# An eight-core attention and expert block: the next scores issued ahead of the transposed probabilities, and weight cuts one chunk earlier

## The chip, the cores and the metric

One Trainium2 chip, eight cores, one launch. Each core works on 128 of the 1024 tokens and reads all weights itself; no core speaks to another. The time is that of the slowest core in device microseconds, and lower is better. PE is TensorE, DVE is VectorE, ACT is ScalarE, POOL is GpSimd, SP is the engine that issues nearly all loads.

## The reference

```
x = x + LN(attn(LN(x)))                 # x: 4 x 256 x 512
x = x + LN(ffn(LN(x)))

attn: q = h Wq^T (32 heads of 128)      # 8 groups of 4 heads
      k, v = (h Wdown^T) Wup^T          # 8 key and value heads
      softmax(causal(q k^T / sqrt 128)) v, then Wo^T
ffn:  silu(g) * u shared expert of 512, plus 16 experts of 128,
      top 2 by softmax of the router, combined with their weights
LN: minus mean, over sqrt(var + 1e-5), no scale
```

## The kernel before, in words

Everything is written out by hand: each engine has one program, in order, and semaphores tie them together. An engine that waits holds up all that stands behind it in its program.

**Weights.** All of them come as "chunks" of 128 x 2048 fp32 (1 MB; the down projections of the experts are half of that). A matrix product in full fp32 accuracy is made of three fast ones: a weight chunk is **cut** into a high part (`cut_hi`, a copy by ACT, L820) and the rest (`cut_lo` = raw - high, by DVE, L595). A cut goes by pieces of half a chunk (128 x 1024). ACT and DVE both walk one list, `PIECES`; DVE's piece waits for ACT's (`hi_done`), PE waits for DVE's (`cut_done`). `STREAM` is the order of the chunks: q0, lat, q1, k, v, q2, q3, o0, q4, o1, q5, o2, q6, o3, q7, o4, o5, o6, o7, gu0, gu1, gu2, dn0, gu3, dn1, ... Raw chunks lie in 6 slots: SP loads chunk c once chunk c - 6 has been cut. Two chunks, the up projections k and v, are used whole, without a cut; the slot of each is free only when PE is through with it. Cut chunks lie in 5 slots.

**Attention.** Eight groups of four heads, i = 0 to 7, in the loop at L502 on PE. `queries(g)` makes the queries of group g (12 matmuls into psQ), ACT copies them out (`q_out`), PE turns them (`turn_queries`, 4 transposes into psX), ACT copies them out again (`q_turn_out`, the tile q_turned), and `scores(g)` multiplies them with the keys (L430 and L431). DVE adds the mask and takes maxima (`row_max`), ACT takes exponentials (`exponentials`), DVE divides (`normalise_probs`), PE turns the probabilities (`turn_probs`, L444 to L446, into psT), ACT and DVE split them (`pT_high`, `pT_low`), and `attend` multiplies with the values (L461 to L466). `o_high` and `o_low` split its result, and `project` (12 matmuls for a group, 3 for each head, into psW, L318 to L322) adds it to the output. The first two groups come with extra work (`late_keys`, `values`), the projections lag by two groups: `PROJECTED[i]` says which groups are projected before and behind `attend(i)`.

**What each engine does in iteration i.** PE: turn_probs(i), two heads of a projection, scores(i+1), attend(i), queries(i+2), the other heads, turn_queries(i+2). ACT: pT_high(i), two cuts, exponentials(i+1), o_high(i), q_out(i+2), the other cuts, q_turn_out(i+2). DVE: pT_low(i), row_max(i+1), two cuts, normalise_probs(i+1), o_low(i), the other cuts. The list `TO_CUT` says how far the cuts have come at the end of each iteration: 2, then six times 4, then 2 pieces.

**Then** statistics of the attention's output and two normalisations (DVE and POOL; PE is kept busy by 46 dummy matmuls, `keep_warm`), the router, and ten pairs of experts (gate_up, silu, turn_hidden, down), with cuts again between the steps.

Of the kernel before, what the change touches and what calls it, by code (L numbers as in the profile page):

```python
# [22 lines left out]
P = 128  # L23
# [4 lines left out]
B, S, HID = 4, 256, 512  # L28
OWN, BLOCK = 128, 64
CH = HID // P  # L30
NG, HPG, D = 8, 4, 128
LAT = 64
UPC = 2
# [7 lines left out]
QUARTER = 512  # L41
RAW_SLOTS, CUT_SLOTS = 6, 5
# [23 lines left out]
STREAM = weight_stream()  # L66
AT = {what: c for c, what in enumerate(STREAM)}


def quarters(c):  # L70
    return 2 if STREAM[c][0] == "dn" else 4
# [6 lines left out]
def piece_quarters(c):  # L78
    return 1 if c < BY_QUARTERS else 2
# [3 lines left out]
WHOLE = ("k", "v")  # L83
CUT = [c for c, (what, _) in enumerate(STREAM) if what not in WHOLE]
# [10 lines left out]

TO_CUT = [("q", i + 3) for i in range(NG - 3)] + [("o", NG - 3), ("o", NG - 1), ("gu", 0)]
FFN_TO_CUT = [("gu", 3)] + [("dn", u) for u in range(1, PAIRS - 2)] + [("dn", PAIRS - 1)] * 2
WARM_START, WARM_FIRST, WARM_MIDDLE = 9, 15, 23  # L100

# [1 line left out]
def build_program(nc, x, mask_in, w_q, w_lat, w_k, w_v, w_o, w_gate, w_gu, w_dn, out):  # L103
    dram = {"q": w_q, "o": w_o, "gu": w_gu, "dn": w_dn, "lat": w_lat, "k": w_k, "v": w_v}

    with ExitStack() as top:
        def sem(name):
            return top.enter_context(nc.semaphore(name))
# [12 lines left out]
        def free():  # L121
            stages.pop().close()
# [26 lines left out]
        neg_half = sb("neg_half", [P, 1])  # L149
        waiter = sb("waiter", [P, 2])  # L150
        mask = sb("mask", [P, P + S])
        x_own, xn_own = sb("x_own", [P, HID]), sb("xn_own", [P, HID])
        xT_hi, xT_lo = cut_pair("xT", [P, CH, S])
        bn = sb("bn", [P, 5, 6])
        mean_var = sb("mean_var", [P, 5, 2])
# [15 lines left out]
        sb, cut_pair = allocators(ExitStack())  # L171

        lat = sb("lat", [P, 2, 2 * UPC, S])[:, :, 0:UPC, :]
        x_other, xn_other = sb("x_other", [P, HID]), sb("xn_other", [P, HID])
        free()

        sb, cut_pair = allocators(ExitStack())
# [3 lines left out]
        probs = sb("probs", [P, 2, P + S])  # L181
        k_t = sb("k_t", [P, NG, S])
        v_hi, v_lo = cut_pair("v", [P, KT, NG * D])
        free()

        sb, cut_pair = allocators(ExitStack())
        x1 = sb("x1", [P, HID])
        x1T = sb("x1T", [P, CH, OWN])
        y_mid = sb("y_mid", [P, HID])
        silu = sb("silu", [P, 2, 2 * INTER])  # L190
        hid = sb("hid", [P, 2, 2 * INTER])
        hid_hi, hid_lo = cut_pair("hid", [P, 2, 2 * OWN])
# [6 lines left out]
        gate_landed = sem("gate_landed")  # L199
        first_landed = [[sem(f"first_landed{c}_{q}") for q in range(4)] for c in range(BY_QUARTERS)]  # L200
        raw_landed = [sem(f"raw_landed{i}") for i in range(RAW_SLOTS)]
        out_stored = sem("out_stored")
        const_step, consts_ready = sem("const_step"), sem("consts_ready")
        hi_done, cut_done = sem("hi_done"), sem("cut_done")
# [21 lines left out]
        def landed(c, q):  # L226

            if c < len(first_landed):
                return first_landed[c][q], 16
            slot = c % RAW_SLOTS  # L230
            return raw_landed[slot], 16 * (c // RAW_SLOTS + (slot >= len(first_landed)))

        def used_up(c):

            what, i = STREAM[c]
            return {"q": (q_mm, i + 1), "lat": (lat_mm, 4), "k": (k_mm, NG), "v": (v_mm, 4), "o": (w_mm, i + 1),
                    "gu": (gu_mm, i + 1), "dn": (d_mm, i + 1)}[what]

        def is_cut(c, q):
            return cut_done, PIECE_AT[c, q] + 1  # L240

        def raw_piece(c, q):
            return raw[c % RAW_SLOTS][:, q * QUARTER:(q + piece_quarters(c)) * QUARTER]

        def cut_piece(slots, c, q):
            return slots[RING_AT[c] % CUT_SLOTS][:, q * QUARTER:(q + piece_quarters(c)) * QUARTER]
# [12 lines left out]
        @block.sync  # L259
        def _(sp):  # L260
            def chunk(c):

                before = c - RAW_SLOTS
                if before >= 0 and STREAM[before][0] in WHOLE:
                    sp.wait_ge(*used_up(before))
                elif before >= 0:
                    sp.wait_ge(cut_done, sum(k <= before for k, _ in PIECES))
                what, i = STREAM[c]
                cols = quarters(c) * QUARTER
                slot = c % RAW_SLOTS  # L270
                sp.dma_start(raw[slot][:, 0:cols], dram[what][i]).then_inc(raw_landed[slot], 16)

            sp.dma_start(x_in[0][:], x[0:P]).then_inc(x_landed[0], 16)
            for c in range(len(first_landed)):
                for q in range(4):
                    at = slice(q * QUARTER, (q + 1) * QUARTER)
                    sp.dma_start(raw[c][:, at], dram[STREAM[c][0]][0][:, at]).then_inc(first_landed[c][q], 16)  # L277
                    if c == 0 and q == 0:
                        sp.dma_start(x_in[1][:], x[P:2 * P]).then_inc(x_landed[1], 16)
            for c in range(len(first_landed), len(STREAM)):  # L280
                chunk(c)
                if c == AT["k", 0]:
                    sp.dma_start(mask[:], mask_in).then_inc(mask_landed, 16)
                if c == RAW_SLOTS:
                    sp.dma_start(w_g[:], w_gate.rearrange("p (c e) -> p c e", c=CH)).then_inc(gate_landed, 16)

            sp.wait_ge(y_added, 1)
            sp.dma_start(out[:, 0:HID // 2], xn[0][:, 0:HID // 2]).then_inc(out_stored, 16)
            sp.wait_ge(out_stored, 32)

        @block.gpsimd
# [17 lines left out]
        def _(pe):  # L309
# [18 lines left out]
                slot = RING_AT[c] % CUT_SLOTS  # L328
                return cut_hi[slot][:, cols], cut_lo[slot][:, cols]

            def whole(c, cols):

                pe.wait_ge(*landed(c, 0))
                return raw[c % RAW_SLOTS][:, cols]

            def keep_warm(n):

# [52 lines left out]
            def keys(g, bank):  # L390
                for c in range(UPC):
                    at = c * NG * D + g * D
                    mm = nc.tensor.matmul(bank, whole(AT["k", 0], slice(at, at + D)), lat[:, 0, c, :],
                                          start=c == 0, stop=c == UPC - 1)
                mm.then_inc(k_mm, 1)

# [13 lines left out]
            def values(n):  # L410

                t, half = n % 2, n // 2
                if n >= 2:

                    pe.wait_ge(v_lo_done, n)
                for c in range(UPC):
                    at = c * NG * D + half * QUARTER
                    mm = nc.tensor.matmul(bank_v[n], lat[:, 1, c, t * P:(t + 1) * P],  # L418
                                          whole(AT["v", 0], slice(at, at + QUARTER)), start=c == 0, stop=c == UPC - 1)
                mm.then_inc(v_mm, 1)  # L420

            def scores(g):
# [11 lines left out]
            def turn_probs(g):  # L434


                pe.wait_ge(prob_done, 4 * g + 4)
                if g:
                    pe.wait_ge(pT_lo_done, g)
                else:  # L440
                    pe.wait_ge(k_done, 4)
                for pair in range(2):
                    to = pair * P
                    nc.tensor.transpose(psT[:, 0, to:to + P], probs[:, pair, 0:P], ident[:])  # L444
                    nc.tensor.transpose(psT[:, 0, 2 * P + to:3 * P + to], probs[:, pair, P:2 * P], ident[:])
                    mm = nc.tensor.transpose(psT[:, 1, to:to + P], probs[:, pair, 2 * P:3 * P], ident[:])  # L446
                mm.then_inc(pT_mm, 1)
# [21 lines left out]
            def project(g, heads):  # L469

                pe.wait_ge(o_hi_done, g + 1)
                if g == 0:

                    pe.wait_ge(v_lo_done, 4)
                mm = three_each(psW[:], [(o_hi[g % 3][:, h, :], o_lo[g % 3][:, h, :],
                                          weights(AT["o", g], slice(h * QUARTER, (h + 1) * QUARTER))) for h in heads],
                                (o_lo_done, g + 1), g == 0 and 0 in heads, g == NG - 1 and HPG - 1 in heads)
                if HPG - 1 in heads:
                    mm.then_inc(w_mm, 1)
# [21 lines left out]

            for i in range(NG):  # L502
                before, behind = PROJECTED[i]
                turn_probs(i)
                if i < 2:
                    late_keys(2 * i + 4)
                for g in before:
                    project(g, (0, 1))
                if i + 1 < NG:
                    scores(i + 1)  # L510
                attend(i)
                if i + 2 < NG:
                    queries(i + 2)
                if i < 2:
                    values(i + 2)
                for g in behind:
                    project(g, (2, 3) if g in before else range(HPG))
                if i + 2 < NG:
                    turn_queries(i + 2)
            project(NG - 1, range(HPG))  # L520
# [66 lines left out]
        def _(dve):  # L587
# [106 lines left out]
            for i in range(NG):  # L694
# [8 lines left out]
                if i < 2:  # L703
                    v_low(i + 2)
                cut(todo - min(2, todo))
            cut(2)

            n_router = [NE]

# [99 lines left out]
            dve.wait_ge(rstd_done, Y + 1)  # L809
            for half in range(2):  # L810
                at = slice(half * HID // 2, (half + 1) * HID // 2)
                nc.vector.scalar_tensor_tensor(out=xn[0][:, at], in0=y_mid[:, at], scalar=rstd[:, Y:Y + 1], in1=x1[:, at],
                                               op0=ALU.mult, op1=ALU.add).then_inc(y_added, 1)

        @block.scalar
        def _(act):
# [95 lines left out]
            for i in range(NG):  # L912
# [12 lines left out]
                cut(todo - min(2, todo))  # L925
                if i + 2 < NG:
                    q_turn_out(i + 2)
            cut(4)

            def silu_gate(u):  # L930
                act.wait_ge(gu_mm, u + 1)
# [28 lines left out]
                cut(todo - ahead)  # L960

            act.wait_ge(y_added, 2)
            act.dma_start(out[:, HID // 2:], xn[0][:, HID // 2:]).then_inc(out_stored, 16)


# [72 lines left out]
```

## Time and profile before

| | |
|---|---|
| median of 3 runs | 167.72 us (167.14 to 168.81) |
| profiled execution | 166.74 us |
| its span, slowest core | 164.9 us (cores: 163.5 to 164.9) |
| PE busy | 154.1 us, 93% |
| DVE busy | 134.3 us, 81% |
| ACT busy | 113.9 us, 69% |
| PE clock granted | 0.991 to 0.999 of full speed on all cores |
| read from memory | 36.4 MB per core, 222 GB/s over the span |

The profiled execution took 166.74 us, of which the span from the first to the last instruction is 164.9; 1.8 us lie around it. Rows give a start in us from the span's start, then a duration in us. Durations of a single matmul (0.4 us for 512 columns) reach beyond the start of the next one, as matmuls overlap: what one costs is the distance of the starts. "x4" is four instructions merged into one row.

### The profile page before, as it was taken

How to read it: one execution, taken by the hardware profiler on the slowest of the kernel's cores; microseconds unless marked ns; L12 is line 12 of the kernel's file. 1: busy time of each engine (PE TensorE's matmuls, PEld its weight loads, DVE VectorE, ACT ScalarE, POOL GpSimd, SP SyncE). 2: the span in 40 equal slices, each digit the busy share in tenths (PEclk: the TensorE clock that was granted, in tenths of full speed). 3: DMA queues.
4: the chain of work that ended last, by engine and by line, in shares of the span. 5: the costliest groups of instructions: out<-in, count | busy, mean ns of one | idle time of the engine just before them, and what ended most of it. 6: DMA issues, size and time to landing. Idle time of an engine off the chain costs nothing.

```text
span 164.9 us, 2403 instructions; the slowest of 8 cores (163.5 to 164.9 us)
## 1 busy us (share of the span) xinstructions
PE 154.1 (93%) x794; PEld 125.7 (76%) x794; DVE 134.3 (81%) x316; ACT 113.9 (69%) x211; POOL 3.5 (2%) x12
## 2 busy tenths in 40 slices
PE   6978898999999999999999999999999999999970
PEld 6866786678686688888888887897877878888750
DVE  2568481469769699989899899988799999999934
ACT  3245672799777889888898988963456777777500
POOL 1110000000000000000000000011000000000001
PEclk9999999999999999999999999999999999999997
DMA  6899999980015399999999946581277489995001
GB/s 117 119 320 277 307 326 348 326 318 22 4 32 223 95 280 272 316 342 334 310 348 385 355 154 250 153 313 51 81 300 211 179 337 226 314 303 216 2 0 64
DMA packets 7355, 36.81 MB, mean 223 GB/s; under 512 B 944, under 2 KB 1328, under 8 KB 3888
## 3 DMA queue, kind: packets, MB, share of 16 engines
q1 hardware_dynamic: 7200, 36.54, 68.8%
q8 instruction: 6, 0.10, 0.3%
q10 hardware_dynamic: 144, 0.13, 0.2%
q14 instruction: 5, 0.04, 0.1%
HBM read 36.41 MB, written 0.26 MB: 222 GB/s over the span
## 4 chain that ended last, share of the span: by engine, by line
PE 59%; DVE 22%; DMA 6%; ACT 4%; issue 4%; SPq 3%; POOL 1%; DVEq 0%; ACTq 0%
DVE cut_lo L595 13%; DMA raw<-w_lat 6%; PE psQ L318 4%; PE psQ L322 4%; PE psQ L319 4%; PE psS L431 4%; PE psS L318 3%; PE psS L319 3%; PE psS L322 3%; PE psW L418 3%; SPq L277 3%; ACT cut_hi L820 2%; PE psO L322 2%; PE psO L318 2%; PE psO L319 2%
## 5 line engine op out<-in xcount | busy, mean ns | idle before, releaser
L595 DVE TENSOR_TENSOR cut_lo<-raw,cut_hi 128x1024 fp32r<-128x1024 f32 (+1 forms) x68 | 76.4, 1156 | 7.0 <-ACT cut_hi L820 6.7
L820 ACT ACTIVATE cut_hi<-raw 128x1024 fp32r<-128x1024 f32 (+1 forms) x68 | 65.2, 1005 | 4.3 <-DMA raw<-w_q 2.7
L874 ACT ACTIVATE probs<-probs,nmax 128x128 f32<-128x128 f32 (+1 forms) x32 | 14.2, 445 | 3.2 <-DVE nmax L651 3.0
L318 PE MATMUL psS<-cut_hi,xT_hi 128*128 128x512 f32 x40 | 16.1, 402 | 0.2 <-ACT xT_hi L820 0.2
L319 PE MATMUL psS<-cut_lo,xT_hi 128*128 128x512 f32 x40 | 15.8, 395 | 0.0
L322 PE MATMUL psS<-cut_hi,xT_lo 128*128 128x512 f32 x40 | 15.5, 395 | 0.0
L339 PE MATMUL psX<-ident 128*128 128x128 f32 x94 | 13.0, 305 | 1.6 <-POOL ident L296 1.6
L318 PE MATMUL psQ<-cut_hi,xT_hi 128*128 128x512 f32 x32 | 13.0, 405 | 1.2 <-DVE cut_lo L595 1.2
L339 PEld LDWEIGHTS psX<-ident 128*128 128x128 f32 x94 | 12.6, 218 | 1.7 <-POOL ident L296 1.6
L318 PE MATMUL psW<-cut_hi,o_hi 128*128 128x512 f32 x32 | 13.1, 411 | 0.4 <-issue 0.4
L322 PE MATMUL psQ<-cut_hi,xT_lo 128*128 128x512 f32 x32 | 12.7, 396 | 0.0
L319 PE MATMUL psW<-cut_lo,o_hi 128*128 128x512 f32 x32 | 12.6, 395 | 0.0
L319 PE MATMUL psQ<-cut_lo,xT_hi 128*128 128x512 f32 x32 | 12.6, 394 | 0.0
L820 ACT ACTIVATE hid_hi<-psT 128x256 fp32r<-128x256 f32 x10 | 3.9, 385 | 10.3 <-PE psT L559 10.3
L647 DVE CUSTOM_DVE_ANT_0 probs<-psS,mask 128x128 f32<-128x128 f32 (+1 forms) x32 | 9.6, 352 | 0.6 <-issue 0.6
L322 PE MATMUL psW<-cut_hi,o_lo 128*128 128x512 f32 x32 | 9.7, 396 | 0.0
L431 PE MATMUL psS<-k_t,q_turned 128*128 128x256 f32 x32 | 9.6, 380 | 0.0
L318 PEld LDWEIGHTS psS<-cut_hi,xT_hi 128*128 128x128 f32 x40 | 7.5, 188 | 2.1 <-ACT xT_hi L820 0.4
L322 PEld LDWEIGHTS psS<-cut_hi,xT_lo 128*128 128x128 f32 x40 | 7.5, 187 | 1.9
L319 PEld LDWEIGHTS psS<-cut_lo,xT_hi 128*128 128x128 f32 x40 | 7.5, 188 | 1.7
L318 PE MATMUL psO<-cut_hi,hid_hi 128*128 128x512 f32 x20 | 8.7, 433 | 0.0
L318 PEld LDWEIGHTS psQ<-cut_hi,xT_hi 128*128 128x128 f32 x32 | 6.0, 188 | 3.0 <-DVE cut_lo L595 1.4
(146 smaller groups left out, 291.6 us busy)
## 6 DMA issues: line engine op xcount, KB each, us to landing
raw<-w_gu SPq DMA_DIRECT2D x10, 1024.0 KB, 6.8
raw<-w_o SPq DMA_DIRECT2D x8, 1024.0 KB, 14.0
raw<-w_q SPq DMA_DIRECT2D x7, 1024.0 KB, 15.4
raw<-w_dn SPq DMA_DIRECT2D x10, 512.0 KB, 5.9
raw<-w_q SPq DMA_DIRECT2D x4, 256.0 KB, 8.3
raw<-w_lat SPq DMA_DIRECT2D x4, 256.0 KB, 8.9
raw<-w_k SPq DMA_DIRECT2D x1, 1024.0 KB, 15.4
raw<-w_v SPq DMA_DIRECT2D x1, 1024.0 KB, 16.8
```

Of the source, the lines that this page charges most:

```text
L277: sp.dma_start(raw[c][:, at], dram[STREAM[c][0]][0][:, at]).then_inc(first_landed[c][q], 16)
L318: nc.tensor.matmul(dst, hi_l, hi_r, start=start and n == 0, stop=False)
L319: nc.tensor.matmul(dst, hi_l, lo_r, start=False, stop=False)
L322: mm = nc.tensor.matmul(dst, lo_l, hi_r, start=False, stop=stop and n == len(pairs) - 1)
L339: nc.tensor.matmul(psX[:, 0:P], ident[:], ident[:], start=True, stop=True)
L418: mm = nc.tensor.matmul(bank_v[n], lat[:, 1, c, t * P:(t + 1) * P], whole(AT["v", 0], slice(at, at + QUARTER)), start=c == 0, stop=c == UP ...
L431: nc.tensor.matmul(psS[:, pair, LATE], q_turned[:, 1, heads, :], k_t[:, g, :], start=True, stop=True).then_inc(score_mm, 1)
L595: nc.vector.tensor_tensor(cut_piece(cut_lo, c, q), raw_piece(c, q), fp(cut_piece(cut_hi, c, q)), ALU.subtract).then_inc(cut_done, 1)
L647: nc.vector.tensor_tensor_reduce(out=probs[:, pair, cols], in0=psS[:, pair, cols], in1=mask[:, cols], scale=float(D) ** -0.5, scalar=-3e38 ...
L820: return nc.scalar.activation(dst, src, ACT.Copy)
L874: nc.scalar.activation(p, p, ACT.Exp, bias=nmax[:, i:i + 1], accum_out=rsum[:, i:i + 1]).then_inc(exp_done, 1)
```

## The change

Four things.

1. **PE.** `scores(i+1)` is issued first in iteration i, ahead of `turn_probs(i)`, and no longer behind the projection. Where a group is projected in two parts, three heads stand ahead of `attend(i)` and one behind it, in place of two and two (in iteration 7 two and two remain).
2. **Cuts.** `TO_CUT` is shifted by one chunk: 4 pieces in every iteration. ACT and DVE cut two pieces more in iteration 0, so that they are one chunk ahead from there on. DVE has 44 pieces behind it when it begins the statistics of the attention, where it had 42, and ACT cuts 4 + 3 pieces there where it cut 2 + 6. At pair 0 of the experts no cut is left.
3. **Buffers.** k and v get buffers of their own (`w_k_raw`, `w_v_raw`). The ring of 6 raw slots holds cut chunks alone, numbered by `RING_AT`: q3 and o0 load at once, without a wait, and no load waits for the keys or values to be used. The router's weights are issued behind q2.
4. **Memory.** `xn_own` moves into a region that is used again later, and the result goes to the new `y_out`.

```diff
-TO_CUT = [("q", i + 3) for i in range(NG - 3)] + [("o", NG - 3), ("o", NG - 1), ("gu", 0)]
+TO_CUT = [("o", i) for i in range(NG - 3)] + [("o", NG - 2), ("gu", 0), ("gu", 2)]
...
+        w_whole = {what: sb(f"w_{what}_raw", [P, 4 * QUARTER]) for what in WHOLE}
...
+        y_out = sb("y_out", [P, HID])
...
             def chunk(c):
 
-                before = c - RAW_SLOTS
-                if before >= 0 and STREAM[before][0] in WHOLE:
-                    sp.wait_ge(*used_up(before))
-                elif before >= 0:
-                    sp.wait_ge(cut_done, sum(k <= before for k, _ in PIECES))
                 what, i = STREAM[c]
+                if what in WHOLE:
+                    sp.dma_start(w_whole[what][:], dram[what][i]).then_inc(whole_landed[what], 16)
+                    return
+                slot, before = RING_AT[c] % RAW_SLOTS, RING_AT[c] - RAW_SLOTS
+                if before >= 0:
+                    sp.wait_ge(cut_done, sum(k <= CUT[before] for k, _ in PIECES))
                 cols = quarters(c) * QUARTER
-                slot = c % RAW_SLOTS
                 sp.dma_start(raw[slot][:, 0:cols], dram[what][i]).then_inc(raw_landed[slot], 16)
...
             for i in range(NG):
                 before, behind = PROJECTED[i]
+                ahead = 3 if i + 1 < NG else 2
+                if i + 1 < NG:
+                    scores(i + 1)
                 turn_probs(i)
                 if i < 2:
                     late_keys(2 * i + 4)
                 for g in before:
-                    project(g, (0, 1))
-                if i + 1 < NG:
-                    scores(i + 1)
+                    project(g, range(ahead))
                 attend(i)
                 if i + 2 < NG:
                     queries(i + 2)
                 if i < 2:
                     values(i + 2)
                 for g in behind:
-                    project(g, (2, 3) if g in before else range(HPG))
+                    project(g, range(ahead, HPG) if g in before else range(HPG))
                 if i + 2 < NG:
                     turn_queries(i + 2)
...
-            cut(2)        # DVE, ahead of the statistics
...
-            cut(4)        # ACT, behind the loop
+            cut(1)
```

## Rows read from the trace of the kernel before

**Rows 1.** The page: the chain that ended last, by engine.

```profile
PE 59%; DVE 22%; DMA 6%; ACT 4%; issue 4%; SPq 3%; POOL 1%; DVEq 0%; ACTq 0%
```

**Rows 2.** Busy time by windows: PE, PEld, DVE, ACT, POOL, granted clock, DMA.

```profile
64.20:73.20 9.00, 9.00 (x50) 7.65 (x49) 8.48 (x22) 7.88 (x17) 0.00 (x0) 1.00 1.03 330
113.70:124.00 10.30, 10.16 (x47) 7.80 (x48) 9.20 (x21) 5.45 (x10) 0.00 (x0) 1.00 0.39 153
```

**Rows 3.** Timeline of PE, iteration 4 (starts 73.22) to iteration 5 (82.25).

```profile
73.22 0.27 PE L444 MATMUL psT<-ident,probs 128*128 128x128 f32 x1
...
73.80 0.48 PE L318 MATMUL psW<-cut_hi,o_hi 128*128 128x512 f32 x1
...
75.28 0.38 PE L430 MATMUL psS<-k_t,q_turned 128*128 128x128 f32 x2
...
76.40 0.58 PE L461 MATMUL psO<-pT_hi,v_hi 128*128 128x512 f32 x1
...
80.42 0.40 PE L318 MATMUL psW<-cut_hi,o_hi 128*128 128x512 f32 x1
...
81.82 0.60 PE L374 MATMUL psX<-ident,q_sb 128*128 128x128 f32 x4
82.25 0.27 PE L444 MATMUL psT<-ident,probs 128*128 128x128 f32 x1
```

**Rows 4.** Timeline of ACT in the same iteration.

```profile
74.52 0.82 ACT L820 ACTIVATE pT_hi<-psT 128x768 fp32r<-128x768 f32 x1
...
77.83 0.40 ACT L874 ACTIVATE probs<-probs,nmax 128x128 f32<-128x128 f32 x1 [0.60 <-DVE nmax L651]
...
79.60 0.58 ACT L820 ACTIVATE o_hi<-psO 128x512 fp32r<-128x512 f32 x1
80.68 0.60 ACT L820 ACTIVATE q_sb<-psQ 128x512 f32<-128x512 f32 x1 [0.51 <-PE psQ L322]
81.18 2.00 ACT L820 ACTIVATE cut_hi<-raw 128x1024 fp32r<-128x1024 f32 x2
83.07 0.59 ACT L820 ACTIVATE q_turned<-psX 128x512 f32<-128x512 f32 x1
```

**Rows 5.** Timeline of PE, the turned queries of groups 1 and 3, scores(3).

```profile
34.50 0.60 PE L374 MATMUL psX<-ident,q_sb 128*128 128x128 f32 x4
...
53.86 0.60 PE L374 MATMUL psX<-ident,q_sb 128*128 128x128 f32 x4
...
57.09 0.49 PE L430 MATMUL psS<-k_t,q_turned 128*128 128x128 f32 x2
```

**Rows 6.** Timeline of ACT, their copies out of psX.

```profile
35.19 0.59 ACT L820 ACTIVATE q_turned<-psX 128x512 f32<-128x512 f32 x1
...
56.45 0.59 ACT L820 ACTIVATE q_turned<-psX 128x512 f32<-128x512 f32 x1
```

**Rows 7.** Timeline of DVE, iterations 4, 6 and the end of 7.

```profile
75.51 0.95 DVE L617 TENSOR_TENSOR pT_lo<-psT,pT_hi 128x768 fp32r<-128x768 f32 x1
...
93.57 0.95 DVE L617 TENSOR_TENSOR pT_lo<-psT,pT_hi 128x768 fp32r<-128x768 f32 x1
...
105.77 2.35 DVE L595 TENSOR_TENSOR cut_lo<-raw,cut_hi 128x1024 fp32r<-128x1024 f32 x2
108.04 0.69 DVE L599 BATCH_NORM_STATS2 bn<-psW 128x6 f32<-128x512 f32 x1
```

**Rows 8.** Waits of the SP queue: total us, times, longest.

```profile
SPq L271 <- PE psQ L393: 23.2, 1, 23.2
```

**Rows 9.** The page: GB/s in 40 slices of 4.12 us.

```profile
GB/s 117 119 320 277 307 326 348 326 318 22 4 32 223 95 280 272 316 342 334 310 348 385 355 154 250 153 313 51 81 300 211 179 337 226 314 303 216 2 0 64
```

**Rows 10.** The chain in order of time: the load that the start waits for.

```profile
6.69 10.21 DMA raw<-w_lat
```

**Rows 11.** Timeline of PE, dummy matmuls at the start.

```profile
1.56 4.21 PE L339 MATMUL psX<-ident 128*128 128x128 f32 x18 [1.56 <-POOL ident L296]
...
6.54 3.51 PE L339 MATMUL psX<-ident 128*128 128x128 f32 x30
```

More of the change, by code:

```diff
@@ L151, in build_program @@
         mask = sb("mask", [P, P + S])
-        x_own, xn_own = sb("x_own", [P, HID]), sb("xn_own", [P, HID])
+        x_own = sb("x_own", [P, HID])
         xT_hi, xT_lo = cut_pair("xT", [P, CH, S])
@@ L173, in build_program @@
         lat = sb("lat", [P, 2, 2 * UPC, S])[:, :, 0:UPC, :]
-        x_other, xn_other = sb("x_other", [P, HID]), sb("xn_other", [P, HID])
+        x_other, xn_other, xn_own = (sb(n, [P, HID]) for n in ("x_other", "xn_other", "xn_own"))
         free()
@@ L201, in build_program @@
         raw_landed = [sem(f"raw_landed{i}") for i in range(RAW_SLOTS)]
+        whole_landed = {what: sem(f"{what}_landed") for what in WHOLE}
         out_stored = sem("out_stored")
@@ L229, in landed @@
                 return first_landed[c][q], 16
-            slot = c % RAW_SLOTS
-            return raw_landed[slot], 16 * (c // RAW_SLOTS + (slot >= len(first_landed)))
+            n = RING_AT[c]
+            slot = n % RAW_SLOTS
+            return raw_landed[slot], 16 * (n // RAW_SLOTS + (slot >= len(first_landed)))
         def used_up(c):
             what, i = STREAM[c]
-            return {"q": (q_mm, i + 1), "lat": (lat_mm, 4), "k": (k_mm, NG), "v": (v_mm, 4), "o": (w_mm, i + 1),
+            return {"q": (q_mm, i + 1), "lat": (lat_mm, 4), "o": (w_mm, i + 1),
                     "gu": (gu_mm, i + 1), "dn": (d_mm, i + 1)}[what]
@@ L242, in raw_piece @@
         def raw_piece(c, q):
-            return raw[c % RAW_SLOTS][:, q * QUARTER:(q + piece_quarters(c)) * QUARTER]
+            return raw[RING_AT[c] % RAW_SLOTS][:, q * QUARTER:(q + piece_quarters(c)) * QUARTER]
         def cut_piece(slots, c, q):
@@ L261, in chunk @@
             def chunk(c):
-                before = c - RAW_SLOTS
-                if before >= 0 and STREAM[before][0] in WHOLE:
-                    sp.wait_ge(*used_up(before))
-                elif before >= 0:
-                    sp.wait_ge(cut_done, sum(k <= before for k, _ in PIECES))
-                what, i = STREAM[c]
+                what, i = STREAM[c]
+                if what in WHOLE:
[4 more added lines that the diff above has]
+                    sp.wait_ge(cut_done, sum(k <= CUT[before] for k, _ in PIECES))
                 cols = quarters(c) * QUARTER
-                slot = c % RAW_SLOTS
                 sp.dma_start(raw[slot][:, 0:cols], dram[what][i]).then_inc(raw_landed[slot], 16)
@@ L283, in _ @@
                     sp.dma_start(mask[:], mask_in).then_inc(mask_landed, 16)
-                if c == RAW_SLOTS:
+                if c == AT["q", 2]:
                     sp.dma_start(w_g[:], w_gate.rearrange("p (c e) -> p c e", c=CH)).then_inc(gate_landed, 16)
             sp.wait_ge(y_added, 1)
-            sp.dma_start(out[:, 0:HID // 2], xn[0][:, 0:HID // 2]).then_inc(out_stored, 16)
+            sp.dma_start(out[:, 0:HID // 2], y_out[:, 0:HID // 2]).then_inc(out_stored, 16)
             sp.wait_ge(out_stored, 32)
@@ L329, in weights, with whole @@
                 return cut_hi[slot][:, cols], cut_lo[slot][:, cols]
-            def whole(c, cols):
-                pe.wait_ge(*landed(c, 0))
-                return raw[c % RAW_SLOTS][:, cols]
+            def whole(what, cols):
+                pe.wait_ge(whole_landed[what], 16)
+                return w_whole[what][:, cols]
             def keep_warm(n):
@@ L392, in keys @@
                     at = c * NG * D + g * D
-                    mm = nc.tensor.matmul(bank, whole(AT["k", 0], slice(at, at + D)), lat[:, 0, c, :],
+                    mm = nc.tensor.matmul(bank, whole("k", slice(at, at + D)), lat[:, 0, c, :],
                                           start=c == 0, stop=c == UPC - 1)
@@ L418, in values @@
                     mm = nc.tensor.matmul(bank_v[n], lat[:, 1, c, t * P:(t + 1) * P],
-                                          whole(AT["v", 0], slice(at, at + QUARTER)), start=c == 0, stop=c == UPC - 1)
+                                          whole("v", slice(at, at + QUARTER)), start=c == 0, stop=c == UPC - 1)
                 mm.then_inc(v_mm, 1)
@@ L811, in _ @@
                 at = slice(half * HID // 2, (half + 1) * HID // 2)
-                nc.vector.scalar_tensor_tensor(out=xn[0][:, at], in0=y_mid[:, at], scalar=rstd[:, Y:Y + 1], in1=x1[:, at],
+                nc.vector.scalar_tensor_tensor(out=y_out[:, at], in0=y_mid[:, at], scalar=rstd[:, Y:Y + 1], in1=x1[:, at],
                                                op0=ALU.mult, op1=ALU.add).then_inc(y_added, 1)
@@ L962, in _ @@
             act.wait_ge(y_added, 2)
-            act.dma_start(out[:, HID // 2:], xn[0][:, HID // 2:]).then_inc(out_stored, 16)
+            act.dma_start(out[:, HID // 2:], y_out[:, HID // 2:]).then_inc(out_stored, 16)
 def owned_blocks(half):
```

## The prediction, made before the changed kernel had run

> **What bounds the kernel now.** I read the busy time by windows first. In the attention loop PE is busy 9.00 of 9.00 us while DVE has 8.48 and ACT 7.88 [rows 2]; the same holds for the two iterations behind it. So the loop runs at the pace of PE's own instructions. The chain of waits gives DVE 22% [rows 1], most of it between 90 and 124 us, but that is a tie: DVE reaches the statistics of the attention at 108.04 without a gap [rows 7], and PE's last projection ends there too. Among the experts PE again has 10.16 of 10.30 us [rows 2]. Then the timelines, for one question: scores(i+1) is to stand directly behind turn_queries(i+1). When are the turned queries ready for it? They need ACT's copy q_turned, and ACT's program has two cuts between q_out and that copy.
>
> **PE's own period.** From turn_probs to turn_probs it is 82.25 - 73.22 = 9.03 us [rows 3]: turn_probs 0.58, two heads of a projection 1.48, scores 1.12, attend and queries together 4.02 (76.40 to 80.42), two heads 1.40, turn_queries 0.43. The order changes none of these costs; the change can only add or remove waits, and there is hardly a wait to remove.
>
> **Moved scores, iterations with one cut pair ahead of the copy (scores 4 to 7).** In the trace queries end at 80.42 on PE; ACT takes q_out at 80.68, cuts from 81.18 and begins q_turned at 83.07, which ends at 83.66 [rows 4]. PE has finished turn_queries at 82.25 [rows 3], so the copy is 1.4 us late already now, and nobody waits, since turn_probs and two heads (0.58 + 1.48) stand between. Those 2.06 us are the cover, and the change takes it away. From the end of queries to the next scores it is then 83.66 - 80.42 + 0.1 for the handover = 3.34 us, whatever PE does there. The 0.1 has one near row: scores(3) started at 57.09, 0.05 behind a copy that ended at 57.04 [rows 5, 6]; I take 0.1 and keep 0.05 to 0.3. PE's work in that stretch shrinks to one head and turn_queries, 0.70 + 0.43, so about 2.2 us of it are idle. The rest of the iteration is scores 1.12, turn_probs 0.58, three heads 1.5 x 1.48 = 2.22, attend and queries 4.02: 7.94. New period 7.94 + 3.34 = **11.28 us**, in place of 9.03.
>
> Does ACT keep up with that, or could it be early? With scores at t = 0, turn_probs ends at 1.70, pT_high starts at about 2.0 and takes 0.82 [rows 4], pT_low starts at 2.95. From pT_low to the exponentials it is 77.83 - 75.51 = 2.32, so 5.27; to o_high 79.60 - 77.83 = 1.77, so 7.04, free by 7.6. q_out can start 0.26 behind the end of queries, at 8.20. ACT is waiting there by 0.6 us, so the cuts can't be earlier than q_out, and q_turned can't be earlier either: they are behind q_out in one in-order program. The three heads (to 3.92) more than cover pT_high and pT_low (to 3.85), so attend adds no wait. Probabilities are needed at the next turn_probs, long after they are ready.
>
> **The first three.** scores(1): the copy ends at 35.78 and PE is free at 34.50 + 0.44 = 34.94 [rows 5, 6]: +0.95 with the handover. scores(3): values(3) delays v_high, then come two cuts and the copy, which ends at 57.04; PE was free of turn_queries at 53.86 + 0.44 = 54.30. The trace shows scores(3) released by just that copy, 2.8 us later, with turn_probs and a projection in between [rows 5, 6]. Moved ahead, it waits +2.84. scores(2): iteration 0 had no cuts behind q_out, with the new TO_CUT it has two, so it becomes like scores(3): +2.84. Together **+6.6 us** at the start of iteration 2.
>
> **The sum of the loop.** Iteration 2 started at 54.30, iteration 6 at 82.25 + 9.03 = 91.28: 36.98 us for four. Four new periods are 45.12: **+8.15**. (Iteration 2 held 0.9 us of small waits, which go.)
>
> **The end of attention.** Between pT_low(6) and the statistics DVE has the same list before and after: 8 pieces, since the cut(2) behind the loop is now in iteration 7. It took 108.04 - 93.57 = 14.47 without a gap [rows 7]. Now pT_low(6) starts 2.95 behind scores(7): 17.42 from the start of iteration 6, where it was 108.04 - 91.28 = 16.76: **+0.65**. PE's own work there (16.4 us and a wait for pT_low(7)) ends just ahead.
>
> **The cuts one chunk earlier.** Two DVE pieces are 108.04 - 105.77 = 2.27 us [rows 7]. They leave pair 0 of the experts and go to iteration 0. In iteration 0 their price is in scores(2) above. Among the experts DVE is relieved of 2.27 us, but PE had only 0.14 us of gaps there [rows 2], so I count **-0.15**, between 0 and -0.3.
>
> **k and v buffers.** SP waited 23.2 us for the keys to be used [rows 8], and the bandwidth falls to 22, 4 and 32 GB/s meanwhile [rows 9]. This goes, but no engine waited for a weight after 25 us, so it is worth 0. At the start it might cost: q3 and o0 are queued earlier while the latent weights are awaited, to 16.90 [rows 10]. By 16.5 us the queue had moved (117 + 119 + 320 + 277) x 4.12 = 3.4 MB [rows 9], of which 2.5 MB stand up to and with the latent weights; so 4 MB queued behind them (q1, k, v, q2) pushed in 0.9 MB. Two more, added at the end, push in 0 to 0.45 MB, 0 to 1.4 us at 320 GB/s. I take 0. The Trainium skill ("DMA: Bandwidth & Descriptors", section Queues, rings and completion order) says that each DMA engine takes descriptors in ring order but that a later one may finish its write first; by that the push is small too. y_out and xn_own change no instruction's size: 0.
>
> **Sum.** 0.95 + 2.84 + 2.84 + 8.15 + 0.65 - 0.15 = **+15.3 us**: the profiled execution would go from 166.74 to 182.0. That execution lay 1.0 below the median of the runs, so against the median: 167.72 + 15.3 = **183.0 us**.
>
> **Rivals.**
>
> Faster: DVE is what ends last from 90 us on, as the chain says [rows 1], and the two cuts that leave the experts come off the path. Price -2.27 us, 165.4 us. It decides only if the six or seven waits for q_turned together stay under 2.3 us, 0.35 each, and if DVE, not PE, was late at pair 1. Against it: the copy ends 1.4 and 2.7 us behind PE already in the trace [rows 3 to 6], and PE's windows are full. 3%.
>
> No change: ACT's copy comes in time for a reason that I don't see, or the waits are taken out of slack between the engines. Then the cuts' -0.15 and little else, 167.6 us. PE's full windows leave no slack. 2%.
>
> The clock: waits of 2.2 to 2.9 us, seven of them, may cost PE's clock. In the windows shown PE waits for 0.14 us at most in all, at a granted clock of 1.00 [rows 2]. A slow stretch has a row: at the start 18 dummy matmuls took 4.21 us, 0.23 each, later 30 took 3.51, 0.117 each [rows 11]; 9 of the slow ones lose 1.0 us. If each of the six longer waits costs one such stretch: +6, 189 us. 8%. The Trainium skill ("TensorE: Matmul & The Clock Gate", section HAM oscillation — how this bites in real kernels) describes kernels whose repeated waits put the engine back to half its clock in every round; that is this rival, and no row here shows it, because PE hardly waited.
>
> The start: the earlier loads delay the latent weights by 1.4 us, on top of the forecast: 184.4 us. 12%. It lies in the range.
>
> **How the numbers follow.** Forecast 75%, start 12%, clock 8%, faster 3%, no change 2%. Bounds of the forecast: handover 0.05 to 0.3 in seven places (-0.35 to +1.4); the first three and the tail by half a microsecond each way; the median of a few runs by 1 us either way. So 180.0 to 188.0, which leaves out the clock, faster and no change, some 13%, and a little of the forecast. About 1% is what a measurement of this kernel can tell from no change. Faster by over 1%: 0.03; within 1%: 0.02; slower: 0.95.
>
> **What the profile after would show.** Right: L430 of PE with six waits of about 2 to 2.9 us, released by ACT q_turned, and one of 0.9; iterations 3 to 6 apart by 11.3 us; DVE idle ahead of pT_lo and of the second cut pair, ACT idle ahead of pT_hi by near 2 us; ACT's order q_sb, two cuts, q_turned unchanged; the bandwidth no longer at 4 GB/s between 37 and 50 us; experts as long as before from the statistics to the end (56.9 us of span behind 108.04). Wrong: a period of 9 us with L430 started right behind L374; or L430 waiting less because ACT's two cuts were over before queries; or matmuls of 512 columns 0.47 apart, which would be the clock. What would make the number wrong with the mechanism right is a copy that is held up by something more than the two cuts, for instance exponentials that end behind the end of queries: ACT's slack there is 0.6 us only.

## Result and the profile after

The changed kernel takes 189.49 us in the median of 4 runs (189.01 to 189.98), the kernel before 167.43 us beside it: ratio 1.133, 95% interval 1.128 to 1.138. It is slower, as forecast, but 22 us slower and not 15: the forecast was 183.0 us with a range of 180.0 to 188.0, and the time lies outside it. The profiled execution took 189.47 us, its slowest core (3) 187.7 us of span. Medians here and in the table of experiments are over all executions, while ratios leave out those in which one die ran longer at a lower clock or which took over 1.5% more than the fastest of the same kernel (in e1 two of ten, 171.58 and 185.94 us).

The page first. The row of the granted clock is new: in the page of before it was 9 in every slice but the last. The four rows are PE, clock and GB/s by 40 slices (of 4.69 us now), and the chain by engine, which answers to [rows 1].

```profile
PE   6989989896797796996978969989999999999990
...
PEclk9999999999699699699996996999999999999996
...
GB/s 95 203 395 299 304 349 325 316 356 288 229 141 105 162 180 150 227 73 224 224 103 199 147 112 217 12 140 295 237 113 224 112 7 360 268 302 296 2 0 56
...
PE 70%; ACT 11%; DVE 9%; DMA 5%; issue 4%; SPq 1%; DVEq 0%; ACTq 0%
```

PE has holes all through the loop, ACT went from 4% to 11% of the chain and DVE fell from 22% to 9%. The load gap of [rows 9] is gone, which helped nothing.

**The waits.** PE's waits by releaser, with total us, times and the longest. The first line is the same on all eight cores, to the tenth.

```profile
PE psS L434 <- ACT q_turned L824: 12.8, 7, 2.6
PE psX L343 <- POOL ident L300: 1.6, 1, 1.6
PE psQ L322 <- DVE cut_lo L600: 0.7, 1, 0.7
PE psO L470 <- DVE pT_lo L622: 0.6, 1, 0.6
```

Seven waits of L434, the first matmul of scores, for the copy of the turned queries: the mechanism that was forecast. One is of 0.7 us, two of 2.6 and four of 1.7. Next an iteration at full clock, on PE and then on ACT, core 3; it answers to [rows 3] and [rows 4].

```profile
87.99 0.49 PE L434 MATMUL psS<-k_t,q_turned 128*128 128x128 f32 x2 [1.72 <-ACT q_turned L824]
...
89.40 0.27 PE L448 MATMUL psT<-ident,probs 128*128 128x128 f32 x1
...
89.98 0.48 PE L322 MATMUL psW<-cut_hi,o_hi 128*128 128x512 f32 x1
...
92.17 0.40 PE L465 MATMUL psO<-pT_hi,v_hi 128*128 128x512 f32 x1
...
96.00 0.40 PE L322 MATMUL psW<-cut_hi,o_hi 128*128 128x512 f32 x1
96.91 0.66 PE L378 MATMUL psX<-ident,q_sb 128*128 128x128 f32 x4
99.28 0.73 PE L434 MATMUL psS<-k_t,q_turned 128*128 128x128 f32 x2 [1.72 <-ACT q_turned L824]
```

```profile
90.26 0.82 ACT L824 ACTIVATE pT_hi<-psT 128x768 fp32r<-128x768 f32 x1 [2.32 <-PE psT L450]
...
96.26 0.60 ACT L824 ACTIVATE q_sb<-psQ 128x512 f32<-128x512 f32 x1 [0.48 <-PE psQ L326]
96.75 2.00 ACT L824 ACTIVATE cut_hi<-raw 128x1024 fp32r<-128x1024 f32 x2
98.64 0.59 ACT L824 ACTIVATE q_turned<-psX 128x512 f32<-128x512 f32 x1
```

From scores to scores it is 99.28 - 87.99 = 11.29 us (forecast 11.28; before 9.03). Queries end at 96.00, the copy ends at 99.23, scores start 0.05 later: 3.28 us from the end of the queries (forecast 3.34). ACT waits 2.32 us for the turned probabilities and 0.48 for the queries, so it has time to spare in every iteration and still delivers the copy late, as two cuts stand ahead of it (e2 below puts them behind it).

**The clock.** Windows of core 3: columns as in [rows 2]; the granted clock is the third number from the end.

```profile
45.50:48.00 2.50, 0.00 (x0) 0.00 (x0) 2.22 (x4) 2.50 (x4) 0.00 (x0) 1.00 1.00 351
48.50:51.30 2.80, 2.80 (x11) 2.33 (x10) 0.46 (x1) 0.00 (x0) 0.00 (x0) 0.50 0.52 155
53.00:59.00 6.00, 6.00 (x26) 4.17 (x24) 5.36 (x19) 5.20 (x13) 0.00 (x0) 1.00 0.14 36
62.90:65.00 2.10, 2.10 (x7) 1.66 (x7) 0.31 (x1) 0.00 (x0) 0.00 (x0) 0.50 0.18 35
66.00:72.00 6.00, 6.00 (x29) 4.87 (x28) 5.09 (x18) 5.06 (x13) 0.00 (x0) 1.00 0.39 119
```

In the first window PE waits, still at a granted clock of 1.00 (2.4 GHz). In the second it does the scores and most of turn_probs at 0.50 (1.2 GHz), and in the third it runs at 1.00 again. The last two windows show the same for the next scores. The same instructions show it one by one: from the first matmul of scores to the first of turn_probs it is 1.41 us with the clock whole (87.99 to 89.40 above) and 2.62 with it halved (core 3, iteration 1):

```profile
48.05 0.69 PE L434 MATMUL psS<-k_t,q_turned 128*128 128x128 f32 x2 [2.61 <-ACT q_turned L824]
48.53 1.06 PE L435 MATMUL psS<-k_t,q_turned 128*128 128x256 f32 x2
49.39 0.63 PE L434 MATMUL psS<-k_t,q_turned 128*128 128x128 f32 x2
49.81 1.06 PE L435 MATMUL psS<-k_t,q_turned 128*128 128x256 f32 x2
50.67 0.42 PE L448 MATMUL psT<-ident,probs 128*128 128x128 f32 x1
```

The starts of L434 on two cores give the price. Core 1: 34.48, 47.05, 59.64, 70.93, 82.24, 95.18, 106.49. Core 3: 35.46, 48.05, 62.30, 75.03, 87.99, 99.28, 112.25. An iteration with values in it takes 12.57 to 12.59 us undisturbed and 14.25 with a stretch at half clock; a later one 11.29 undisturbed and 12.73 to 12.97 with one. From scores(7) to the statistics it is 17.58 on the undisturbed cores (4 and 5) and 18.8 to 19.3 on the six with one. So one such stretch costs 1.2 to 1.7 us (on core 7 one was longer and cost 2.9). Core 3 had five, core 1 two, and their spans are 187.7 and 182.3. Which waits were followed by one differs from core to core, and the mean clock of a core differs from run to run.

**The end.** DVE of core 3, the last pT_low but one and the start of the statistics; it answers to [rows 7].

```profile
116.62 0.96 DVE L622 TENSOR_TENSOR pT_lo<-psT,pT_hi 128x768 fp32r<-128x768 f32 x1 [3.46 <-ACT pT_hi L824]
...
128.82 2.35 DVE L600 TENSOR_TENSOR cut_lo<-raw,cut_hi 128x1024 fp32r<-128x1024 f32 x2
131.09 0.69 DVE L604 BATCH_NORM_STATS2 bn<-psW 128x6 f32<-128x512 f32 x1
```

14.47 us lie between, exactly as before, and from the statistics to the end of the span 56.6 us, where it was 56.9.

### The profile page after: what moved, and what is told of

It is laid out like the page before. It is cut to its first block, busy times and chain, and to the rows that moved or that the text cites. A ratio compares the mean times of both kernels' runs of the same rounds, so it can differ in the third digit from the quotient of the medians.

```text
span 187.7 us, 2406 instructions; the slowest of 8 cores (182.3 to 187.7 us)
## 1 busy us (share of the span) xinstructions
PE 165.1 (88%) x794; PEld 132.3 (70%) x794; DVE 135.5 (72%) x316; ACT 114.2 (61%) x211; POOL 4.0 (2%) x12
## 4 chain that ended last, share of the span: by engine, by line
PE 70%; ACT 11%; DVE 9%; DMA 5%; issue 4%; SPq 1%; DVEq 0%; ACTq 0%
ACT cut_hi L824 7%; PE psS L435 6%; PE psS L322 5%; DMA raw<-w_q 5%; PE psS L326 4%; PE psS L323 4%; DVE cut_lo L600 4%; PE psS L434 4%; PE psQ L322 4%; PE psQ L326 4%; PE psQ L323 4%; PE psW L422 3%; PE psX L343 3%; PE psW L322 2%; PE psW L326 2%
## 5 line engine op out<-in xcount | busy, mean ns | idle before, releaser
L622 DVE TENSOR_TENSOR pT_lo<-psT,pT_hi 128x768 fp32r<-128x768 f32 x8 | 7.7, 957 | 21.8 <-ACT pT_hi L824 21.8
L434 PE MATMUL psS<-k_t,q_turned 128*128 128x128 f32 x32 | 8.9, 371 | 13.4 <-ACT q_turned L824 12.8
L824 ACT ACTIVATE pT_hi<-psT 128x768 fp32r<-128x768 f32 x8 | 6.5, 813 | 23.2 <-PE psT L450 23.2
L434 PEld LDWEIGHTS psS<-k_t,q_turned 128*128 128x128 f32 x32 | 7.1, 244 | 16.4 <-ACT q_turned L824 14.5
L322 PE MATMUL psW<-cut_hi,o_hi 128*128 128x512 f32 x32 | 13.7, 428 | 0.0
L435 PE MATMUL psS<-k_t,q_turned 128*128 128x256 f32 x32 | 13.6, 518 | 0.0
## 6 DMA issues: line engine op xcount, KB each, us to landing
w_k_raw<-w_k SPq DMA_DIRECT2D x1, 1024.0 KB, 13.1
```

The lines of the kernel that those rows point to most:

```text
L322: nc.tensor.matmul(dst, hi_l, hi_r, start=start and n == 0, stop=False)
L434: nc.tensor.matmul(psS[:, pair, EARLY], q_turned[:, 0, heads, :], k_t[:, g, 0:P], start=True, stop=True)
L435: nc.tensor.matmul(psS[:, pair, LATE], q_turned[:, 1, heads, :], k_t[:, g, :], start=True, stop=True).then_inc(score_mm, 1)
L622: nc.vector.tensor_tensor(dst, src, fp(hi), ALU.subtract).then_inc(done, by)
L824: return nc.scalar.activation(dst, src, ACT.Copy)
```

## The experiments

Ratios are against the kernel before, in runs on the same chip, with their 95% interval. The last column is the mean clock on the cores of the profiled execution.

| kernel | median us | ratio | clock |
|---|---|---|---|
| e1, scores back | 168.77 | 1.007 (1.003 to 1.011) | 0.993 to 0.999 |
| e2, copy ahead of the cuts | 174.59 | 1.041 (1.034 to 1.049) | 0.992 to 1.000 |
| e3, dummies in the waits | 182.47 | 1.089 (1.081 to 1.097) | 0.992 to 1.000 |
| e4, scores moved alone | 180.84 | 1.077 (1.065 to 1.088) | 0.982 to 0.995 |
| e5, two heads ahead | 183.22 | 1.094 (1.087 to 1.100) | 0.974 to 0.986 |
| e6, buffers alone | 167.37 | 1.000 (0.996 to 1.003) | 0.991 to 1.000 |
| e7, shifted cuts and buffers | 167.34 | 0.999 (0.995 to 1.002) | 0.982 to 1.000 |
| e8, cover rebuilt | 171.51 | 1.026 (1.018 to 1.033) | 0.992 to 1.000 |
| e9, dummies in the long waits | 186.33 | 1.118 (1.113 to 1.124) | 0.972 to 0.987 |
| e10, few dummies | 185.09 | 1.110 (1.105 to 1.116) | 0.978 to 0.999 |

**e1: the scores back in their place, all else changed.**

```diff
                 ahead = 3 if i + 1 < NG else 2
-                if i + 1 < NG:
-                    scores(i + 1)
                 turn_probs(i)
...
                     project(g, range(ahead))
+                if i + 1 < NG:
+                    scores(i + 1)
                 attend(i)
```

> The changed kernel with one part undone: scores(i+1) stand behind the projected heads again, ahead of attend. Buffers, cuts one chunk ahead and three heads stay. If the moved scores are the cause, the waits of L434 for the copy q_turned go (at most 0.5 us left, at scores(2), which has two late cuts before it now) and the time is 166.5 to 168 us. If the shifted cuts or the buffers share the cause, it stays over 172 us.

168.77 us. Without the move of the scores nearly nothing of the 22 us is left. PE's waits for q_turned are down from 12.8 to 0.2 us. But 1.3 us are left over the kernel before, and the time lies above the expected 166.5 to 168. The timeline of PE shows where: L378 begins 9.31 us apart (63.96, 73.27), not 9.03. With one head behind the queries PE comes to turn_queries before ACT's q_sb is there:

```profile
72.83 0.40 PE L326 MATMUL psW<-cut_hi,o_lo 128*128 128x512 f32 x1
73.27 0.66 PE L378 MATMUL psX<-ident,q_sb 128*128 128x128 f32 x4
```

```profile
72.62 0.60 ACT L824 ACTIVATE q_sb<-psQ 128x512 f32<-128x512 f32 x1 [0.65 <-PE psQ L326]
```

The copy ends at 73.22, and from the last matmul to L378 it is 0.44 us and not 0.23. The table of waits has it under PEld, the weight load; e7, with two heads behind the queries, has no such line:

```profile
PEld psX L378 <- ACT q_sb L824: 1.9, 4, 0.5
```

**e2: ACT's copy ahead of its last cuts.**

```diff
-                cut(todo - min(2, todo))
                 if i + 2 < NG:
                     q_turn_out(i + 2)
+                cut(todo - min(2, todo))
```

> The changed kernel, but ACT copies the turned queries out ahead of its last two cuts of an iteration, not behind them. If the two cuts ahead of the copy are what makes PE wait, each wait falls from 2 to 2.6 us to about 0.9 (turn and copy themselves), the iterations lie 10.2 us apart in place of 11.3, the clock stays whole since no wait is long, and the time is 173.5 to 176 us. If the waits had another cause (scores needing the key copies or the maxima), nothing much changes: over 186 us.

174.59 us, as expected: 15 us of the 22 come back by the order of two steps on ACT, the clock's share with them: no core has a stretch at half clock in the loop. The waits, same columns as above:

```profile
PE psS L434 <- ACT q_turned L824: 4.9, 7, 0.7
```

L434 starts 10.26 to 10.27 us apart (67.82, 78.09, 88.35). What is left is the turn and the copy themselves, which nothing covers.

**e3: dummy matmuls in the waits.**

```diff
             def scores(g):
+                if g:
+                    pe.wait_ge(score_max, 4 * g)
+                for _ in range((0, 0, 9, 9, 6, 6, 6, 6)[g]):
+                    nc.tensor.matmul(psS[:, 0, 0:P], ident[:], ident[:], start=True, stop=True)
                 pe.wait_ge(q_done, g + 1)
                 pe.wait_ge(k_done, g + 1)
-                if g:
-                    pe.wait_ge(score_max, 4 * g)
```

> The changed kernel with dummy matmuls of 128 columns on PE in the gap where it waits for q_turned (9 ahead of scores 2 and 3, 6 ahead of scores 4 to 7; they write the bank that the scores then overwrite). They fit into the wait and add no work to the path. If the missing 6 us over the forecast are the clock that falls after the waits, the granted clock stays at 1.00 all through the loop, all cores come close together, and the time is 182 to 184 us. If the slow matmuls have another cause, or the surplus is not the clock, it stays near 189 us.

182.47 us. This kernel does more work than the changed one, waits for the same copy and is 7.0 us faster. The nine dummies stand in the row as 18 matmuls. Core 1, ahead of scores(2), and its granted clock over the same stretch:

```profile
45.34 2.17 PE L431 MATMUL psS<-ident 128*128 128x128 f32 x18
48.13 0.49 PE L436 MATMUL psS<-k_t,q_turned 128*128 128x128 f32 x2 [0.62 <-ACT q_turned L826]
48.46 0.60 PE L437 MATMUL psS<-k_t,q_turned 128*128 128x256 f32 x2
```

```profile
45.50:48.00 2.50, 2.02 (x19) 1.83 (x17) 2.20 (x4) 2.50 (x4) 0.00 (x0) 1.00 0.90 315
48.20:51.30 3.10, 3.10 (x20) 2.82 (x21) 0.89 (x2) 0.81 (x1) 0.00 (x0) 1.00 0.67 238
```

Scores lie 12.58, 11.30, 11.30, 11.30, 11.30 us apart (48.13, 60.71, 72.01, 83.31, 94.61, 105.91), every iteration at its undisturbed length. No core shows the clock at 0.50 anywhere in the loop, and the spans lie between 179.1 and 180.8 us, where the changed kernel had 182.3 to 187.7. DVE starts the statistics at 123.49; the forecast's terms up to there add up to 108.04 + 15.43 = 123.47.

```profile
123.49 0.70 DVE L606 BATCH_NORM_STATS2 bn<-psW 128x6 f32<-128x512 f32 x1
```

**e4: the kernel before with the scores moved and nothing else.**

```diff
+                if i + 1 < NG:
+                    scores(i + 1)
                 turn_probs(i)
...
                     project(g, (0, 1))
-                if i + 1 < NG:
-                    scores(i + 1)
                 attend(i)
```

> The kernel before with the move of the scores alone: no new buffers, old cuts, two heads ahead and two behind. Waits by the copy's place: 0.95, 0.9 (iteration 0 has no late cuts here), 2.8, then four of 1.5, since two heads now stand behind the queries and fill part of the wait; iterations 10.5 us apart. Time 177 to 180 us, up to 182 if some waits cost the clock. If the shift of the cuts is to blame: about 168 us.

180.84 us, over the main expectation and within its "up to 182". The waits on core 5 are 0.74, 0.73, 2.62 and then 1.31 to 1.34; scores lie 10.69 us apart (71.64, 82.33), expected 10.5. The clock fell on three of eight cores, each time behind the wait of 2.6 us. Core 0 kept its clock and has 178.3 us of span all the same: it waited 4.0 us for cut weights near the start, where core 1 (175.5 us) waited 1.0. So the slowest core here is made late by either of two things, and only one of them was in the expectation.

The move alone thus costs 13 us of the 22. From scores(1) to the statistics, with a whole clock, e4 takes 83.66 us (core 1, 34.95 to 118.61) and e3, which has the whole change, 87.94 (core 1, 35.55 to 123.49). Of the 4.28 us between them 1.88 are the two cuts that the new `TO_CUT` puts ahead of the copy in iteration 0 (scores(1) to scores(2) 10.70 us in e4, 12.58 in e3), and 4 x 0.60 = 2.4 the third head ahead of `attend`. With the scores in their old place the first of these cost nothing (e7) and the second 0.28 an iteration (e1): what a part of the change costs depends on the other parts.

**e5: two heads ahead and two behind, in the changed kernel** (`ahead = 2` for all iterations).

> The changed kernel with two heads of a projection ahead of attend and two behind, as before, in place of three and one; scores stay first. If PE's wait for q_turned is of fixed length from the end of the queries, a head moved behind them is free: four iterations become 10.7 us in place of 11.3, the waits 1.3 in place of 1.7 us. Fewer slow stretches of the clock too. Time 182 to 186.5 us. If the heads don't matter: 189 us.

183.22 us: 6.3 us less than the changed kernel. L434 at 75.45, 86.14, 96.84, 107.53 on core 4: 10.69 us apart in place of 11.29, since a head behind the queries fits into the wait. That is 4 x 0.6 = 2.4 us; the rest goes with the clock. The four waits of 1.7 us became waits of 1.3, and behind those the clock never fell: 11 stretches at half clock on the eight cores in place of 27.

**e6: new buffers alone** (order, heads and cuts as before), **and e7: shifted cuts and buffers** (the changed kernel with scores back and two heads ahead).

> The kernel before with own buffers for keys and values, the renumbered ring, and y_out; old order, old cuts, two and two heads. The forecast counted them at nothing: within 0.5 us of the kernel before. If earlier loads disturb the start: up to 1.4 us slower.

> The changed kernel without the move of the scores and with two heads ahead: what is left is the cuts one chunk ahead and the buffers. With scores back and three heads ahead the iterations lay 9.31 us apart and not 9.03. If that comes from the single head behind the queries (the turn then waits for the copy q_sb), it is 9.03 here and the time is 167.0 to 168 us. If the shifted cuts cause it, 9.3 and 168.7 us remain.

Both are no different from the kernel before within 0.6%. So own buffers and cuts one chunk ahead cost nothing and bring nothing while the scores stand in their old place, and the 1.3 us of e1 come from the three heads: e7 is e1 with two, and its iterations lie 9.03 us apart again (65.01, 74.04). The 0.982 in e7's row is its slowest core, 2: there PE waited 1.95 us for cut weights at the start, up to 12.76, and then had a granted clock of 0.51 from 13.1 to 16.5. So a wait can cost the clock elsewhere too.

**e8: the cover built again.**

```diff
+                if i >= 3 and i + 1 < NG:
+                    scores(i + 1)
                 turn_probs(i)
...
+                if i < 3:
+                    scores(i + 1)
                 attend(i)
...
+                halves = i + 2 < NG and behind
...
+                    if halves:
+                        project(g, (2,))
...
                     turn_queries(i + 2)
+                if halves:
+                    project(behind[0], (3,))
```

with `ahead = 2`, and ACT as in e2. `halves` is true in iterations 2 to 5.

> The changed kernel with the cover rebuilt: from iteration 3 on scores stand first, but the queries are turned ahead of the last head of a projection, and ACT copies them out ahead of its last cuts; two heads ahead; iterations 0 to 2 issue scores behind the heads. PE should wait under 0.3 us for each copy. If the place of the scores costs only by the copy's lateness, the time is 167.5 to 169.5 us. If scores first costs by itself: over 172 us.

171.51 us, a miss: it lies above the expected 167.5 to 169.5, and short of the "over 172" of the other case. It keeps the clock. L434 starts 9.74 us apart, 0.7 over the kernel before. PE, one iteration:

```profile
64.27 0.40 PE L326 MATMUL psW<-cut_hi,o_lo 128*128 128x512 f32 x1
64.75 0.66 PE L378 MATMUL psX<-ident,q_sb 128*128 128x128 f32 x4
65.17 0.48 PE L322 MATMUL psW<-cut_hi,o_hi 128*128 128x512 f32 x1
65.48 0.39 PE L323 MATMUL psW<-cut_lo,o_hi 128*128 128x512 f32 x1
65.72 0.40 PE L326 MATMUL psW<-cut_hi,o_lo 128*128 128x512 f32 x1
66.10 0.49 PE L434 MATMUL psS<-k_t,q_turned 128*128 128x128 f32 x2
...
67.51 0.27 PE L448 MATMUL psT<-ident,probs 128*128 128x128 f32 x1
```

turn_queries again begins 0.48 us behind the matmul ahead of it and not 0.23, scores begin 0.38 behind theirs. Scores that stand first take 1.41 us (66.10 to 67.51), where they took 1.12 in their old place [rows 3]. These three are read from the rows and not tested one by one. The three intervals between scores 4 and 7 hold 2.1 us of the 4.2 that e8 is over the kernel before; the rest lies ahead of them and behind, and no run takes it apart. So the early place of the scores isn't free even where the long wait is gone, and it bought nothing here.

**e9: dummies in the two long waits alone; e10: three dummies in each of the six.**

> The changed kernel with dummy matmuls (9) in the two long waits alone, ahead of scores 2 and 3 (2.6 us each); the four waits of 1.7 us stay empty. If both kinds of wait cost the clock, as the profile of the changed kernel shows slow stretches behind both, the time lies between 182.5 and 189.5 us: 184.5 to 187.5, with no slow stretch behind scores 2 and 3. If only the long waits matter, 182 to 183 us.

> The changed kernel with only 3 dummy matmuls at the start of each of the six waits (0.7 us of work each), so that about 1.0 to 1.9 us stay empty. The four shorter waits then leave 1.0 us, under the 1.3 that showed no slow stretch with two heads; the two longer ones leave 1.9, over the 1.7 that did. Expected: at most one or two slow stretches on a core, all behind scores 2 and 3, and 182.5 to 185.5 us. If only full cover helps: 187 us or more.

186.33 us and 185.09 us, both within what was expected. In e9 the clock was whole behind the two filled waits on all cores and fell 15 times behind the 32 waits of 1.8 us that stayed empty. In e10 it fell seven times, each time behind scores 2 or 3. Counted over the eight cores of each profiled execution, stretches at half clock behind a wait of a given idle length:

| idle before scores | kernel | followed by half clock |
|---|---|---|
| 2.6 us | changed | 9 of 16 |
| 2.6 us | e5 | 11 of 16 |
| 2.6 us | e4 | 3 of 8 |
| 1.9 us | e10 | 7 of 16 |
| 1.8 us | e9 | 15 of 32 |
| 1.7 us | changed | 18 of 32 |
| 1.3 us | e4, e5 | 0 of 64 |
| 1.0 us and less | e10, e3, e2 | 0 of 136 |

## Why the prediction was wrong

**What bounds the kernel.** Right, as far as tested. e6 takes waits away from SP, e7 gives DVE and ACT a chunk of lead as well, and nothing moves: neither the loads nor the cuts set the pace.

**Scores behind turn_queries wait for the copy.** Right in place, and right in the period. Seven waits, undisturbed period 11.29 for 11.28, 3.28 us from queries to scores for 3.34, the long iteration 12.58. The statistics start at 123.49 in e3, forecast 123.47. e1 shows that it is the move, e2 that it is the two cuts ahead of the copy, e3 that the mechanism without the clock gives 182.5 us; the forecast said 183.0.

Two things in it were less exact than the sum. "The order changes none of these costs" is not so: scores that stand first take 1.41 us (87.99 to 89.40) for 1.12, attend and queries 3.83 (92.17 to 96.00) for 4.02, and the period came out to 0.01 us because such errors cancel, which is luck. And the waits themselves were put at "about 2 to 2.9 us": four of the six are of 1.7. Turn_queries begins 0.91 us behind the end of the queries and not 0.70, and its row lasts 0.66 us where the distance of starts, 0.43, was taken. (pT_low ends by the prediction's own terms at 2.95 + 0.95 = 3.90 and not 3.85, which is still ahead of 3.92.)

**The first three and the end of attention.** Right: +0.95, +2.84 and +2.84 were forecast, and PE idles 0.74, 2.6 and 2.6 us there. From scores(7) to the statistics it is 17.58 us for 17.42, on the cores with a whole clock there.

**Cuts one chunk earlier and the buffers.** Right at next to nothing with the scores in place: e6 and e7. With the scores first the cuts of iteration 0 cost 1.88 us (e4 against e3), for which the forecast had 2.84 - 0.95 = 1.89 in its wait of scores(2). That loads at the start could cost up to 1.4 us does not show in either.

**The clock: this is the step that failed.** The sum had no term for it, that is, it put what the waits do to PE's clock at nothing. It stood among the rivals at 8%, "189 us", and was left out of the range; it came, at 189.5. The reason for the low chance was that PE's windows were full at a granted clock of 1.00, "because PE hardly waited". That was evidence of nothing: the change itself made waits of 1.7 and 2.6 us, and the trace of before had no row of a PE that had waited so long in the loop. It was an unknown cost without an upper bound from the rows near it, and the range should have reached to it. The rival's price was off in both factors, and that it named 189 is luck: six stretches of 1.0 us were assumed, sized by a row of dummy matmuls at the start; the slowest core had five, which cost 1.67, 1.44, 1.67, 1.68 and 1.26 us, 7.7 us in all. Without them its span would be 187.7 - 7.7 = 180.0; the forecast of 182.0 for the profiled execution, less the 1.8 us around the span, is 180.2.

A second thing enlarged it. The metric is the slowest of eight cores. With half clock behind about half of the waits, the cores had two to five stretches, and the time is that of the unluckiest one. The mean span of the cores is 185.2 us, 2.5 lower.

The Trainium skill ("TensorE: Matmul & The Clock Gate", section HAM oscillation — how this bites in real kernels) describes a kernel whose waits for data, some 3 to 5 us in each round, put the engine back to half clock every time. e3, 7.0 us faster for the dummies alone, agrees in kind. In degree these traces differ: waits of 1.7 and 2.6 us were enough, and only about half of them were followed by half clock.

**Three heads ahead.** The forecast took them into the period and was right in the sum, but didn't say that they have a price of their own: 0.28 us an iteration where the scores are not first (e1 against e7), 0.6 us where they are (e5), because they take PE's work out of the place where PE waits.

## What to carry to other kernels

Before moving a step ahead, look at who must finish its input and what stands ahead of that in the other engine's program: here the input was already 1.4 us late and hidden, and ACT's two cuts ahead of the copy made six of the seven scores wait 1.7 to 2.6 us. When a change gives TensorE repeated waits where it had none, a full clock in the profile of before is no reason to leave the clock out: put a term for it into the sum or at least into the range, and remember that the slowest core takes the worst draw. Work moved into a wait is free, and work moved out of one is paid for.

## What the hardware showed beyond that

- Dummy matmuls in the waits made the kernel faster, 182.5 against 189.5 us, with the same waits for the same copy.
- Behind idle times of 1.7 to 1.8 us the granted clock went to 0.50 in about half of the cases (33 of 64), behind 1.3 us in none of 64, in these kernels. One such stretch cost 1.2 to 1.7 us in nearly all cases, whether it stood behind 1.7 or behind 2.6 us. What decides which waits are followed by one stays open.
- In the profiled execution of the kernel before, all eight cores ran dense matmuls (PE busy 93% on the slowest) at a mean granted clock of 0.991 to 0.999.
